# Products of scores and values on 32 output partitions each, interleaved over four head groups

### Which function is being tuned?

```python
def step(S, qkv_t):
    q_t, k_t, v_t = qkv_t
    S = gamma[None, :, None, None] * S + k_t[..., :, None] * v_t[..., None, :]
    o_t = jnp.einsum('bhd,bhde->bhe', q_t, S)
    return (S, o_t)
...
y = _group_norm(y, gn_w, gn_b).reshape(Bx, Tx, Dx)
y = g * y
x = x + y @ Wo.T
```

### Which lines change?

A weight tile now has 32 columns, those of one head group, and a product writes the 32 partitions of that group in the output's bank. The loop runs over the four groups innermost, so neighbouring products go to different groups. The number of products and their streamed columns stay. The wait for the low part of group g's scores moves with the loop: all four waits of a unit now stand ahead of the unit's first four products. GpSimd fills the smaller tiles with as many copies of the same size as before.

```diff
-        VS = VZB.rearrange(
-            "p (u i w r d) -> p u i w r d", u=2, i=SC, w=2, r=NPAIR)
+        VS = VZB[:, 0:2 * 2 * SC * NPAIR * 32].rearrange(
+            "p (u w h k r d) -> p u w h k r d", u=2, w=2, h=2, k=SC // 2, r=NPAIR)
...
-            base = VS[CS * head:CS * head + CS, u % 2, half, part, 0, DH * head:DH * head + DH]
-            chunk = SC // 2 * 2 * NPAIR * D
-            return bass.AP(base.tensor, base.offset, [list(base.ap[0]), [chunk, SC // 2], [D + 2 * DH, NPAIR],
+            base = VS[CS * head:CS * head + CS, u % 2, part, half, 0, 0, DH * head:DH * head + DH]
+            return bass.AP(base.tensor, base.offset, [list(base.ap[0]), [2 * 32, SC // 2 * HG], [32 + 2 * DH, 2],
                                                       [1, DH]])
...
-                                "p t (r a e) -> p t r a e", a=2, e=DH)[:, :, :, head, :]
+                                "p t (g r a e) -> p (t g) r a e", g=HG, a=2, e=DH)[:, :, :, head, :]
...
-                for r in range(NPAIR):
-                    g = r // 2
-                    if i == 0 and r % 2 == 0:
-                        pe.wait_ge(sem("plo_ready"), HG * u + g + 1)
+                for rr in range(2):
                     for wv, wp in PARTS:
-                        at = (2 * i + r % 2) * CS
-                        last = nc.tensor.matmul(y, VS[:, u % 2, i, wv, r, :],
-                                                PP[:, wp, HG * (u % 2) + g, at:at + CS],
-                                                start=(c % TC == 0 and r == wv == wp == 0),
-                                                stop=(r == NPAIR - 1 and wv == 1))
+                        at = (2 * i + rr) * CS
+                        for g in range(HG):
+                            if i == 0 and rr == wv == wp == 0:
+                                pe.wait_ge(sem("plo_ready"), HG * u + g + 1)
+                            last = nc.tensor.matmul(y[32 * g:32 * g + 32, :],
+                                                    VS[:, u % 2, wv, i % 2, i // 2, 2 * g + rr, :],
+                                                    PP[:, wp, HG * (u % 2) + g, at:at + CS],
+                                                    start=(c % TC == 0 and rr == wv == wp == 0),
+                                                    stop=(rr == wv == 1))
```

### What does the profiler show before the change?

How to read it: one execution, slowest core, us unless ns; L and a number is a source line. 1 busy time by engine, 2 the same in 40 slices (tenths; PEclk the granted TensorE clock), 3 DMA queues, 4 the chain that set the end, 5 groups by cost and what they waited for, 6 DMA issues and landing times.

```text
span 369.9 us, 7854 instructions
## 1 busy us (share of the span) xinstructions
PE 266.8 (72%) x3076; PEld 217.4 (59%) x3079; DVE 235.3 (64%) x670; ACT 133.8 (36%) x273; POOL 139.5 (38%) x171
## 2 busy tenths in 40 slices
PE   0799899999884897989999435453699998860000
PEld 0377779999883475757888434352567876650000
DVE  3789949899985876786875765548814532110484
ACT  2677373343321757365554300000032242300345
POOL 7045141778483200000212100000767888666250
PEclk9999589998896999999999655555589999995555
DMA  8400000000019100000022310000001020200303
GB/s 225 192 0 4 4 2 2 4 4 4 4 23 385 50 1 1 2 0 2 0 59 57 113 9 0 1 2 0 3 21 19 2 20 1 19 2 0 113 0 113
DMA packets 17556, 13.51 MB, mean 37 GB/s; under 512 B 5776, under 2 KB 16656, under 8 KB 17136
## 3 DMA queue, kind: packets, MB, share of 16 engines
q1 hardware_dynamic: 13808, 12.31, 10.3%
q0 software_dynamic: 3712, 0.70, 1.9%
HBM read 10.49 MB, written 4.52 MB: 41 GB/s over the span
## 4 chain that ended last, share of the span: by engine, by line
PE 22%; DVE 14%; issue 9%; POOL 7%; DMA 5%; ACT 3%; POOLq 0%; ACTq 0%; DVEq 0%
POOL acc_dram L582 5%; PE ring L865 4%; DMA acc_dram<-PB,idx 4%; PE ring L609 3%; PE ring L825 2%; PE ring L811 2%; DVE PB L1530 2%; DVE stats L1367 2%; POOL QT L571 2%; PE ybank L825 1%; PE ring L910 1%; PE ybank L865 1%; ACT KD L1154 1%; PE ybank L910 1%; DVE KD L1633 1%
## 5 line engine op out<-in xcount | busy, mean ns | idle before, releaser
L571 POOL DMA_INDIRECT QT<-rows_dram,idx x24 | 24.6, 1025 | 56.2 <-DVE idx L1580 49.5
L582 POOL DMA_INDIRECT acc_dram<-PB,idx x24 | 37.0, 1541 | 13.7 <-issue 6.2
L693 PE MATMUL ybank<-PB,VZB 128*128 128x64 bf16 x768 | 33.3, 206 | 1.1 <-DVE PB L1251 1.0
L693 PEld LDWEIGHTS ybank<-PB,VZB 128*128 128x128 bf16 x768 | 32.5, 110 | 2.1 <-DVE PB L1251 1.5
L1069 ACT CAST PB<-P 128x512 bf16<-128x512 f32 x32 | 19.8, 618 | 31.6 <-DVE P L1318 31.5
L1147 ACT ACTIVATE M<-ring,VC 128x320 f32<-128x320 f32 x11 | 5.8, 527 | 65.4 <-PE ring L910 65.3
L865 PE MATMUL ring<-PB,onesb 128*128 128x56 bf16 x128 | 14.5, 282 | 18.5 <-DVE PB L1530 18.5
L505 POOL TENSOR_TENSOR SM<-SR,C 128x128 f32<-128x128 f32 x28 | 15.7, 560 | 31.8 <-DVE SR L1337 14.2
L552 POOL TENSOR_TENSOR GT<-QD,mv 128x512 f32<-128x512 f32 x3 | 3.1, 1042 | 62.7 <-DVE mv L1370 62.7
L493 POOL COPY VZB<-Hb 64x128 bf16<-64x128 bf16 x64 | 24.6, 385 | 3.6
L660 PE MATMUL ring<-QT,BIG 32*128 32x64 bf16 x768 | 23.6, 195 | 2.1 <-DVE P L1318 1.3
(11 more groups left out here) (270 smaller groups left out, 691.7 us busy)
## 6 DMA issues: line engine op xcount, KB each, us to landing
BIG<-ew_dram SPq DMA_DIRECT2D x2, 2048.0 KB, 10.4
W<-w_dram SPq DMA_DIRECT2D x1, 1124.0 KB, 8.4
X<-x_dram SPq DMA_DIRECT2D x4, 256.0 KB, 5.8
KD<-acc_dram SPq DMA_DIRECT2D x4, 256.0 KB, 3.4
out_dram<-HT SPq DMA_DIRECT2D x4, 256.0 KB, 2.3
rows_dram<-GT SPq DMA_DIRECT2D x3, 256.0 KB, 2.4
acc_dram<-GT SPq DMA_DIRECT2D x3, 256.0 KB, 2.8
VC<-vec_dram SPq DMA_DIRECT2D x1, 656.0 KB, 9.2
```

The lines of the kernel that those rows point to most:

```text
L571: nc.gpsimd.indirect_dma_start(out=XE[0:CH[c], e % XS, c, :], out_offset=None, in_=rows, in_offset=bass.IndirectOffsetOnAxis(ap=idx[0:CH[c ...
L582: nc.gpsimd.indirect_dma_start(out=acc, out_offset=bass.IndirectOffsetOnAxis(ap=idx[0:CH[c], e, c:c + 1], axis=0), in_=YE[0:CH[c], 3 * (e ...
L693: last = nc.tensor.matmul(y, VS[:, u % 2, i, wv, r, :], PP[:, wp, HG * (u % 2) + g, at:at + CS], start=(c % TC == 0 and r == wv == wp == 0 ...
```

### How fast was the old version?

| what | before |
|---|---|
| time, median of 3 runs | 372.01 us (370.69 to 372.36) |
| span of the profiled execution | 369.9 us |
| PE / PEld busy | 266.8 / 217.4 us |
| DVE busy | 235.3 us |
| ACT / POOL busy | 133.8 / 139.5 us |
| products of scores and values (L693), 768 | 33.3 us of PE, 32.5 us of PEld |
| scores (L660), 768 | 23.6 us of PE |
| values into weight tiles (L493), 64 | 24.6 us of POOL |

### What happened to the run time?

Slower: a run takes 0.99% more time than it did.

The changed kernel takes 377.0 us (median of 20 runs, 374.64 to 379.76) against 373.57 us for the kernel before on the same chips: a ratio of 1.0099, 95% interval 1.0068 to 1.0129. I had forecast 369.9 us and a range of 366.0 to 375.0.

What follows compares the result with a forecast made beforehand. The prediction took VectorE to bound the stage from 60 us on and products to set the pace only in the first unit: 372.0 us less 2.1 us for earlier scores gave 369.9 us, range 366.0 to 375.0.

Steps and rivals of the forecast that it cites:

- Neighbours overlap, to half or a third of the present time: Score and value products, 44 to 110 us: neighbours in four column groups overlap, cutting their time to half to a third.
- The first unit's products, halved, bring the scores 2.1 us earlier: First unit, 44.28 to 49.71 us: about 4.2 us of products, halved, end VectorE's 4.75 us wait about 2.1 us sooner.
- the forecast gain: At the first unit: scores about 2.1 us earlier, passed on by a busy VectorE, 372.0 to 369.9 us.
- From 60 us on a faster TensorE would mostly wait for VectorE: From 60 us on: VectorE is busy 9.1 to 9.6 us of every 10, so faster products there bring little.
- its sign: Whole kernel: faster, 369.9 us from 372.0, with chances 0.48 faster, 0.34 within half a per cent, 0.18 slower.
- The strongest way to the other side: Narrow products: unhidden weight loads make each cost nearly 54 ns, about 0.6 us more per group of 24; slower overall 0.18.
- The 380 us: Whole kernel if weight loads no longer hide: TensorE passes VectorE as the limit, at about 380 us.
- the smaller risk: TensorE's granted clock: a less busy TensorE is granted the low clock for longer; no size or chance of its own.
- The early wait for all four score groups: Unit starts: the new order needs all four score groups before its fourth product, so TensorE would wait more; no size.

### Why was the prediction wrong?

**Main cause.** The products got cheaper, but from about 64 to 111 us the granted clock stood at 0.50, the 1.2 GHz level, where it had averaged 0.89 before, and everything else on TensorE took nearly twice as long: the scores of a unit 4.58 us in place of 2.60. A unit then took TensorE 10 to 12 us, where VectorE, which had set the pace, had needed 8.1 to 9.1 us from one unit's first masking to the next; VectorE now waited 6.3 us more.

What in the change took the clock down is shown in part. The change puts 32-column products between 128-column f32 products of state and query (the state products), so TensorE changes its form twice in every chunk. Such changes lower it even where TensorE has more to do: four narrow products a chunk put into the old kernel, with its waits for the scores moved ahead, brought the clock from 0.89 to 0.67 and made it 4.2% slower (1.0289 to 1.0552); the waits alone left the clock at 0.81. Fewer products lower it as well: the old kernel with 10 of its 24 wide products a chunk, and no change of form, fell to 0.66. The changed kernel has both, the changes of form and products that take as little time (24 in 0.29 us at the full clock, as those 10). The remedy worked on the time and hardly on the clock: with the state product made narrow too (below: the all-narrow kernel), which leaves no change of form within a chunk, the kernel ran at 0.9939 of the time before (0.989 to 0.9988) in place of 1.0099, at a clock of 0.61.

What a change of form costs directly is read from pitches. The state product took 0.25 us before and 0.37 beside narrow products at the full clock, 0.47 and 0.62 at the low one. The 24 products took 0.44 us at the low clock between wide neighbours and 0.34 between narrow ones. So, as an estimate, about 0.25 us of the 0.53 us a chunk that the all-narrow kernel saved at the low clock are changes of form; the rest is the state product, whose narrow form took 0.20 us in place of 0.47. How much of its gain each part gives was not separated. This direct price is not the loss: a chunk of the changed kernel was shorter than before at either level, 0.66 us against 0.95 and 1.06 against 1.76. The Trainium skill (TensorEngine Tiling (Array Packing), Key Properties) says that a change of the tiling mode, not of the tile alone, drains TensorE; the longer pitches agree, by 0.12 to 0.15 us on each state product.

**"Neighbours overlap, to half or a third of the present time": right.** 24 products went from 0.70 to 0.29 us at the full clock. Overlap is not all of it: with neighbours on the same partitions they took 0.50 us.

**"The first unit's products, halved, bring the scores 2.1 us earlier": failed.** That stretch shrank from 5.43 us (44.28 to 49.71) to 4.05 us (43.19 to 47.24), a gain of 1.38 us. But the stretch began at the low clock, and before the change the clock had risen during the third group of products; now it rose only within the eight products of the gates behind them, which took 5.10 us in place of 3.68, 1.42 us more. VectorE's wait there was 4.78 us against 4.75. In the all-narrow kernel it was 2.46 us, a gain of 2.29 us: there the forecast gain did appear.

**"From 60 us on a faster TensorE would mostly wait for VectorE": failed, and it cost the forecast its sign.** It took the clock of the kernel before for granted. At 0.50 in place of 0.89 TensorE was busy in all 46 us from 64 to 110 us, and VectorE waited for it.

**The strongest way to the other side, weight loads that no longer hide, did not come about:** even with neighbours on the same partitions, 24 narrow products took 0.50 us against 0.70 for wide ones. The 380 us set beside it has no sum behind it: 0.6 us in each of 32 groups are 19 us, and what VectorE's pace would absorb of them was not worked out. The way that did, a clock that stays low, was named last and as the smaller risk, without a time; at the low clock the prices were at hand, since the trace of before had scores at both levels, 2.67 and 4.63 us for 96.

**The early wait for all four score groups** was given no price of its own, and in the changed kernel it had next to none: TensorE waited 0.20 us for scores there. That it is free in general is not shown: with it alone the old kernel ran at 1.0051 of its time (0.9995 to 1.0107), with waits of 0.46, 1.16 and 0.82 us at unit starts and a clock of 0.81 in the stage.

**What stays open.** Why the clock falls is not one thing. With 10 of 24 wide products, no change of form and the same product time as the changed kernel at the full clock (0.29 us), it fell to 0.66, yet by the ratio the time did not rise (0.9962, 0.9907 to 1.0017); with four narrow products and more work it fell to 0.67 and the time rose; with both it was 0.50. Each of these clocks is of one trace. A lower clock alone costs little as long as what is left for TensorE fits into VectorE's time: from a unit's scores to its last product the all-narrow kernel took 8.12 us at 1.2 GHz (72.38 to 80.50), where the changed kernel took 9.35 (76.85 to 86.20). Whether the changes of form act on the clock through the pauses they make inside TensorE, which the profile counts as busy, was not shown. No run brought the changed kernel's own products back to the full clock.

### What carries over to other kernels?

When a change makes TensorE's work shorter or splits it into another tile form, price the rest of the stage at the lower clock as well: if the stage no longer fits there, the gain can turn into a loss. Before you mix tile forms in a loop, try one form throughout: here the kernel with narrow tiles between wide f32 products lost 1.0%, and with the f32 product narrow too it gained 0.6%. A TensorE that reads as fully busy can still have slowed down: the state product's pitch went from 0.25 to 0.37 us without a gap in the records, so compare pitches of a known group between two traces.

### What did the runs show that I had not expected?

- A 32-column product is shorter even without overlap: 24 took 0.50 us in the same column group, 0.29 over four groups, against 0.70 with 128 columns, all at the full clock with 64 streamed columns.
- The f32 product of state and query gains over four column groups too: at the low clock four narrow ones had a pitch of 0.20 us together, where a wide one had 0.47.
- The clock fell and stayed at 0.50 for some 47 us while the records show TensorE busy without a gap. With twelve wide products of zero weights added to each chunk it was 0.65, and the kernel took 384.69 us at best.
